# Attention-times-value passes issued two by two, every second step

### Which function is being tuned?

```python
def _L0_attn_ref(x, ln_g, ln_b, w_qkv, b_qkv, w_rel, w_out, b_out):
    b, t, dim = x.shape                      # 8, 512, 128
    hd, H = w_rel.shape                      # 8, 16
    xn = (x - mu) * jax.lax.rsqrt(var + LN_EPS) * ln_g + ln_b
    qkv = (xn @ w_qkv + b_qkv).reshape(b, t, 3, H, hd)
    q, k, v = ...
    scores = jnp.einsum('bhqd,bhkd->bhqk', q, k) * hd ** (-0.5)
    bias = ...                               # depends on the distance of query and key, and on the head
    attn = jax.nn.softmax(scores + bias, axis=-1)
    out = jnp.einsum('bhqk,bhkd->bhqd', attn, v)
    return jnp.transpose(out, (0, 2, 1, 3)).reshape(b, t, dim) @ w_out + b_out

x = x + _L0_attn_ref(xn, ...) + _L0_ffn_ref(xn, ...)
```

### What does the change do?

`av` is no longer called once in each step. At its place in every step with an even number it is called twice, for the two steps before; the steps with odd numbers have none. The last two passes of a sequence are issued in step 0 of the next one, and those of the last sequence after its last step. The number of matmuls, their operands, the ring of 16 probability tiles (four steps) and the waits of the other engines are as they were.

```diff
                         score_tile_of(s, b, i)
-                        if i == AV_AFTER[kind] and s > 0:
-                            av(s - 1, b)
-                        elif i == AV_AFTER[kind] and kind != "first":
-                            av(STEPS - 1, b - 1)
+                        if i == AV_AFTER[kind] and s % 2 == 0:
+                            if s > 0:
+                                av(s - 2, b)
+                                av(s - 1, b)
+                            elif kind != "first":
+                                av(STEPS - 2, b - 1)
+                                av(STEPS - 1, b - 1)
                         if i < 3 and plan(kind, s, i) is not None:
                             name, whose = plan(kind, s, i)
                             use(name, of[whose])
...
             bodies(pe, body)
+            av(STEPS - 2, B - 1)
             av(STEPS - 1, B - 1)
```

### What does the profiler show before the change?

The page is one execution under the profiler, slowest core; times in us unless marked ns, Lnnn a source line. Parts: engine busy times, 40 slices in busy tenths (PEclk is TensorE's granted clock), DMA queues, the critical chain, the costliest instruction groups (busy, mean ns, idle before and its releaser), DMA issues.

```text
span 500.4 us, 9672 instructions
## 1 busy us (share of the span) xinstructions
PE 467.2 (93%) x2618; PEld 184.4 (37%) x2618; DVE 379.2 (76%) x730; ACT 336.3 (67%) x650; POOL 175.1 (35%) x292
## 2 busy tenths in 40 slices
PE   3619999999999999999999999999999999999984
PEld 2402434333443344333443343333443344333321
DVE  6818796888768887888778887888778877888810
ACT  1200486777777867777677777787677877777783
POOL 6750641436134532426053622435053612300000
PEclk9999999999999999999999999999999999999999
DMA  7740021011211122011210131111111031110000
GB/s 243 167 107 0 1 71 45 30 36 48 86 34 33 32 80 60 28 31 45 85 32 32 32 100 48 28 36 64 54 32 32 32 103 45 32 32 24 1 2 21
DMA packets 22534, 25.54 MB, mean 51 GB/s; under 512 B 4182, under 2 KB 19062, under 8 KB 22518
## 3 DMA queue, kind: packets, MB, share of 16 engines
q1 hardware_dynamic: 22518, 25.35, 17.6%
HBM read 15.11 MB, written 7.60 MB: 45 GB/s over the span
## 4 chain that ended last, share of the span: by engine, by line
PE 86%; SPq 5%; DVE 2%; DMA 2%; ACT 2%; issue 1%; ACTq 0%; DVEq 0%
PE av_ps L489 25%; PE max_ps L464 23%; PE sc_ps L477 22%; PE sh_ps L408 6%; PE sh_ps L403 5%; PE sh_ps L413 4%; SPq L332 3%; DVE negmax L697 2%; DMA K<-parts_k 2%; PE sh_ps L443 1%; ACT probs L547 1%; SPq L326 1%; SPq L324 1%; DMA Q<-nm_rows 1%; SPq L325 0%
## 5 line engine op out<-in xcount | busy, mean ns | idle before, releaser
L697 DVE TENSOR_REDUCE negmax<-max_ps 128x1 f32<-128x512 f32 x512 | 326.1, 682 | 86.1 <-PE max_ps L464 85.7
L547 ACT ACTIVATE probs<-sc_ps 128x512 f32<-128x512 f32 x512 | 274.7, 601 | 72.3 <-PE sc_ps L477 69.5
L464 PE MATMUL max_ps<-K,Q 96*128 96x512 bf16 x512 | 200.3, 394 | 11.2 <-DMA K<-parts_k 11.2
L477 PE MATMUL sc_ps<-Q,K 98*128 98x512 bf16 x512 | 193.0, 381 | 1.2 <-ACT probs L547 0.8
L489 PE MATMUL av_ps<-probs,V 128*32 128x512 f32 x1024 | 136.4, 605 | 0.7 <-ACT probs L547 0.7
L464 PEld LDWEIGHTS max_ps<-K,Q 96*128 96x128 bf16 x512 | 50.5, 99 | 129.4 <-DVE negmax L697 70.0
L836 POOL TENSOR_TENSOR V<-v_stage,row_sb 128x32 f32<-128x32 f32 x128 | 28.2, 251 | 163.8 <-PE av_ps L489 83.4
L477 PEld LDWEIGHTS sc_ps<-Q,K 98*128 98x128 bf16 x512 | 50.0, 98 | 48.6 <-ACT probs L547 12.4
L489 PEld LDWEIGHTS av_ps<-probs,V 128*32 128x32 f32 x1024 | 20.1, 108 | 54.3 <-ACT probs L547 39.4
L613 ACT CAST nm_rows<-sh_ps 16x128 bf16<-16x128 f32 x32 | 8.1, 252 | 34.0 <-PE sh_ps L443 34.0
L556 ACT COPY o_raw<-av_ps 128x512 f32<-128x512 f32 x32 | 18.8, 587 | 8.9 <-PE av_ps L489 8.2
(11 more groups left out here) (79 smaller groups left out, 346.2 us busy)
## 6 DMA issues: line engine op xcount, KB each, us to landing
scratch<-parts_q SPq DMA_DIRECT2D x7, 384.0 KB, 2.5
scratch<-parts_k SPq DMA_DIRECT2D x7, 384.0 KB, 2.5
Q<-scratch SPq DMA_DIRECT2D x28, 96.0 KB
K<-scratch SPq DMA_DIRECT2D x28, 96.0 KB
out<-y_sb SPq DMA_DIRECT2D x8, 256.0 KB, 2.4
Q<-scratch SPq DMA_DIRECT2D x28, 64.0 KB
K<-scratch SPq DMA_DIRECT2D x28, 64.0 KB
Q<-nm_rows SPq DMA_DIRECT2D x64, 4.0 KB, 1.7
```

The lines of the kernel that those rows point to most:

```text
L464: nc.tensor.matmul(max_ps[:, bank(4 * pos + i), :], Q[0:KMAX, head, i * P:(i + 1) * P], K[0:KMAX, head, :], start=True, stop=True).then_in ...
L477: nc.tensor.matmul(sc_ps[:, bank(4 * s + i), :], K[:, head, kt * P:(kt + 1) * P], Q[:, head, :], start=True, stop=True).then_inc(score_til ...
L547: nc.scalar.activation(probs[:, (4 * s + i) % RING, :], sc_ps[:, bank(4 * s + i), :], ACT.Exp, scale=SCALE).then_inc(probs_ready, 1)
L697: nc.vector.tensor_reduce(negmax[:, g % 2, col:col + 1], max_ps[:, bank(4 * pos + i), :], AX.X, ALU.max, negate=True).then_inc(rows_maxed, 1)
```

### How fast was the old version?

| | |
|---|---|
| time, median of 3 runs | 503.44 us (502.68 to 505.07) |
| profiled execution, span | 500.4 us |
| PE busy (matmuls) | 467.2 us, 93% |
| DVE busy | 379.2 us, 76% |
| ACT busy | 336.3 us, 67% |
| POOL (GpSimd) busy | 175.1 us, 35% |
| chain that ended last, by engine | PE 86%, SP's queue 5%, DVE 2%, DMA 2%, ACT 2% |
| of that chain: `av` L489, max tiles L464, score tiles L477 | 25%, 23%, 22% |

### Faster or slower?

Change in run time: +2.8%.

The changed kernel took 519.31 us in the median of 4 runs (515.29 to 524.69), against 503.29 us before (502.68 to 505.07). The ratio is 1.0276, 95% interval 1.0211 to 1.0342: slower. The run of 524.69 us is one of the slow ones, which the median counts and the ratio leaves out. The profiled execution took 520.0 us, its span is 518.1 us.

The account below looks back on a forecast made before the run. TensorE was taken to bound the kernel at full clock, VectorE close behind; four pairs gaining 0.19 us and four losing 0.2 to 0.45 us gave +0.6 us per sequence, about +5 us in all: 508 us, 80% range 495 to 518 us.

Parts of the forecast that it names:

- the mechanism of the light steps: Steps without extra products: TensorE issues no max tile during a pair, three banks hold only 1.86 us, so VectorE idles 1.2 us.
- The saving of a pair: Two attention-times-value passes back to back on TensorE: 1.9 us in place of 2.09 us, 0.19 us saved per pair.
- The loss in two light steps: Two steps without extra products: 6.15 us against 5.70 us before, 0.45 us lost, VectorE idle 1.2 us.
- the sum over the pairs of a sequence: Four pairs gaining 0.19 us and four losing 0.2 to 0.45 us: +0.6 us per sequence, about +5 us over eight.
- the 0.8 to 1.8 us that I had allowed: Total loss per sequence of the four pairs without enough extra products, at 0.2 to 0.45 us each.
- The four heavy ones: Four pairs per sequence with extra products between the tiles: VectorE catches up there, so each gains 0.19 us.

### Why was the prediction right in its direction and too small in its size?

I forecast 508 us with a range of 495 to 518 us and slower as the likeliest outcome; measured were 519.31 us against 503.29 us, ratio 1.0276 (1.0211 to 1.0342). The direction held, and so did the mechanism of the light steps. The change costs 13 to 16 us where I had 5 us, about three times as much, and the time lies above the range.

**The main cause** is that VectorE, which takes the row maximum of every max tile, runs dry while TensorE works through two attention-times-value passes in a row. There are only three banks of max tiles, 1.9 us of work for VectorE, and TensorE stays away for longer than that. Afterwards TensorE catches up, finds all three banks full, and in the light steps goes at VectorE's pace of 0.60 us a tile instead of its own 0.44 us until the next pair. The number that shows it: with passes in pairs a middle sequence took 57.47 us instead of 55.52 us, 1.95 us longer. With every row maximum taken over half the columns, and nothing else altered, pairs took 55.16 us against 55.37 us for single passes, 0.21 us shorter. Both comparisons change the order and the lateness of the passes alike and leave all buffers alone. The 2.16 us between them (1.95 + 0.21) therefore hang on VectorE's time for a tile. The new order costs something by itself too, in single windows, as the table below shows, but with a fast VectorE the pairs' saving outweighs it. With the two passes one place apart, a max tile and a score tile between them, a middle sequence took 59.15 us, 1.68 us more than in pairs: nearly the whole 8 x 0.23 = 1.84 us of saving was lost, and little was won back.

**The saving of a pair: right.** Predicted were 1.9 us from the start of a pair to the next max tile and 0.19 us saved a pair. Measured were 1.86 us (216.73 to 218.59) and 0.23 us, so TensorE could have saved 64 x 0.23 = 15 us. The Trainium skill, page "TensorE: Matmul & The Clock Gate", section "Part 3: Packing small matmuls — row/col tiling", says that small matmuls at different tile positions run at the same time in one array; the trace agrees, with eight records of 605 ns that fill 1.07 us.

**The loss in two light steps: right for steps 10 and 11.** Predicted was that two steps without extra products go from 5.70 to 6.15 us, by 0.45 us, with VectorE idle 1.2 us. Steps 10 and 11, which hold one small product more, went from 5.80 to 6.25 us, by 0.45 us, and VectorE idled 1.09 us.

**The step that failed: the sum over the pairs of a sequence.** I took it that in four pairs of eight the extra products between the tiles let VectorE catch up, that these four gain 0.19 us each, and that the other four lose 0.2 to 0.45 us. That made +0.6 us a sequence and +5 us in all. These are the windows from pair to pair in a middle sequence, in us, from the starts of the passes in TensorE's timeline; in the last three columns every row maximum is taken over half the columns, with single passes and with pairs:

| steps | before | after | difference | halved reduces, single | halved reduces, pairs | difference |
|---|---|---|---|---|---|---|
| 0 to 2 | 7.50 | 7.56 | +0.06 | 7.50 | 7.30 | -0.20 |
| 2 to 4 | 7.24 | 7.24 | 0.00 | 7.09 | 6.89 | -0.20 |
| 4 to 6 | 7.95 | 8.34 | +0.39 | 7.96 | 8.33 | +0.37 |
| 6 to 8 | 7.64 | 7.30 | -0.34 | 7.64 | 7.31 | -0.33 |
| 8 to 10 | 7.03 | 7.62 | +0.59 | 7.02 | 7.09 | +0.07 |
| 10 to 12 | 5.80 | 6.25 | +0.45 | 5.80 | 5.67 | -0.13 |
| 12 to 14 | 6.13 | 6.45 | +0.32 | 6.13 | 5.89 | -0.24 |
| 14 to 0 | 6.23 | 6.71 | +0.48 | 6.23 | 6.68 | +0.45 |
| sum | 55.52 | 57.47 | +1.95 | 55.37 | 55.16 | -0.21 |

The four windows from step 8 on, the lighter ones, lost 1.84 us together, just above the 0.8 to 1.8 us that I had allowed. The four heavy ones, which were to gain 0.76 us, came out at +0.11 us. Four things were missed.

- Extra products are work for VectorE as well: it reads their results out between the row maxima, so in a heavy window it has more to catch up with. In steps 0 and 1 it came to the result of one product behind three row maxima, and the next product, which needs the same PSUM bank, started 0.22 us late; with halved reduces it was not late. With halved reduces the first two windows gain 0.20 us each, just the predicted 0.19 us; with full ones they gain nothing.
- A single pass used to stand among products that go through one shared PSUM bank (the output projection `out`, the transpose `o0` and the feed-forward product `r` in steps 5 and 6), and filled the time in which VectorE empties that bank. Without it TensorE waits 0.6 us there, which turns a gain of 0.23 us into a loss of 0.39 us. It does so with halved reduces too (+0.37 us), and with `o0` issued one place later most of the wait moved on to the next product (window 8.39 us).
- The last tile of a sequence, for VectorE and for ScalarE, has the bank of the tile two before it and not three. Its max tile, in step 9, waited 0.67 us after the change and not at all before; that window lost most, 0.59 us. With halved reduces this tile was still 0.30 us late, which eats the pair's saving (+0.07 us). Its score tile, in step 15, was 0.35 us late with halved reduces; with the exponentials of ScalarE halved as well that window took 6.32 us in place of 6.68 us.
- Where the loop over the sequences turns, TensorE's next tile comes 0.46 us after the last and not 0.22 us, in every kernel that has no pass in step 15. With single passes this does not show. It makes 0.24 us of the last window's loss.

So the loss of the lighter windows came out near my bound in part by luck: with halved reduces the windows of steps 8 and 9 and of steps 14 and 15 still lose 0.07 and 0.45 us, by the two causes named last, which I had not counted. No run removes those two by themselves. They are read from the timelines.

From the first max tile to the end of the profiled span the kernel took 462.5 us before and 475.9 us after, 475.2 us when repeated: 13 us from the change. Of the profiled spans' difference of 17.7 us the other 4.3 us are start-up. They are within what start-up varies by: the same changed kernel had its first max tile at 42.2 us in one execution and at 50.3 us in another, and the runs of the kernel before, from 502.47 to 514.41 us, put its own at about 38 to 50 us, if the rest took as long as in its profile.

### What carries over to other kernels?

Batching work of the busiest engine saves switches between kinds of work, here 0.23 us a pair, but it also makes that engine stay away from its consumers. Compare the length of the batch with what the consumers' buffers hold (here 1.9 us against 3 x 0.62 us) and with the consumer's slack over a whole period (here 0.37 us in 2.85 us): if the buffers cannot bridge it and the slack is small, the consumer becomes the limit between the batches. Look also at what the moved work used to hide, such as the turnaround of a shared bank or the turn of a loop, and whether every tile has as many buffers as the rest; and where two profiles of a kernel differ, take the period of its loop before the span.

### What did the runs show of the hardware that I had not expected?

- The start varies far more than the loop. The wait for the first transfers into K and Q ended at 37.9, 40.1, 41.4, 42.2, 45.7, 50.3, 50.9 and 53.1 us in eight profiles whose start differs in nothing on the transfers' side, while the middle sequences of one kernel, from the second on, repeat to 0.1 us.
- A turn of the loop cost TensorE about 0.24 us between two tiles (0.46 us in place of 0.22 us) where no pass stood shortly before it, and nothing where one did.
- The granted TensorE clock of the profile is no guide to the start. It stands at 0.50 (the 1.2 GHz level) in the profile after and at 1.00 in the one before, between the same points; 17 max tiles took 9.83 and 9.82 us, with VectorE's row maxima as their pace. But work that TensorE paces itself was as slow in both, too. A feed-forward product (`kact` and `w_sb`, eight small matmuls) filled 2.08 us before, at 1.00, and 2.08 us after, mostly at 0.50; in the loop, at 1.00, they fill 1.05 us in both. So TensorE ran no faster in this stretch before the change than after it, whatever the column says. Why it says 1.00 there is not shown. The product before and after, from PE's timeline:

```profile
49.41 2.08 PE L408 MATMUL sh_ps<-w_sb,kact 128*128 128x128 f32 x8
```

```profile
53.74 2.08 PE L390 MATMUL sh_ps<-w_sb,kact 128*128 128x128 f32 x8
```

The stretches from 45 to 50 us, as busy times of PE, PEld, DVE, ACT and POOL, then PEclk, before and after:

```profile
45.00:50.00 5.00, 4.32 (x11) 1.29 (x10) 4.67 (x11) 0.26 (x1) 0.00 (x0) 1.00 0.00 0
```

```profile
45.00:50.00 5.00, 5.00 (x9) 0.83 (x8) 5.00 (x9) 0.00 (x0) 0.00 (x0) 0.50 0.00 0
```

The mean granted clock of a run (0.998 before, 0.967 after) would have been a wrong explanation of the slower time: from 60 us to the last 5 us of the span it is 1.00 in both.
